# Second sixteen-head attention: the products of the context in eight pieces between the first rounds, with an own order of VectorE and GpSimd in those rounds

**Profiler page.** One profiled execution on the slowest core, in us unless ns is written; L12 is line 12 of the kernel. 1 busy time (PEld: TensorE's weight loads), 2 busy tenths in 40 slices (PEclk: granted clock), 3 DMA queues, 4 the chain that ended last, 5 costly groups with the idle time before them and its releaser, 6 DMA issues. The chain is left out here.

```text
span 887.9 us, 21438 instructions
## 1 busy us (share of the span) xinstructions
PE 783.9 (88%) x6551; PEld 589.0 (66%) x6551; DVE 587.2 (66%) x1759; ACT 504.1 (57%) x1364; POOL 417.0 (47%) x736
## 2 busy tenths in 40 slices
PE   8999996998899989999978868999979888679991
PEld 4666663998467867768757644766657646559991
DVE  8899983444567777878755557899947636643333
ACT  3677772775267757567635623777753333246662
POOL 5467764001535546565363346665236605534541
PEclk9999996999999999999999985899999877779996
DMA  9999941331000000000005510000000431122215
GB/s 312 384 406 403 276 202 44 93 94 48 14 13 14 16 17 23 17 27 14 14 28 122 144 44 24 19 20 21 1 1 1 126 90 35 44 59 69 70 50 158
DMA packets 69998, 78.97 MB, mean 89 GB/s; under 512 B 13184, under 2 KB 59408, under 8 KB 69632
## 3 DMA queue, kind: packets, MB, share of 16 engines
q1 hardware_dynamic: 57392, 61.17, 21.3%
q0 software_dynamic: 6368, 13.38, 5.0%
q10 hardware_dynamic: 6128, 3.06, 1.2%
HBM read 31.61 MB, written 45.96 MB: 87 GB/s over the span
## 5 line engine op out<-in xcount | busy, mean ns | idle before, releaser
L341 POOL DMA_INDIRECT routed_region<-routed_lines,line_slots x96 | 95.8, 997 | 46.9 <-DVE line_slots L308 23.5
L1499 PE MATMUL banks<-exps,work 128*128 128x128 f32 x718 | 104.5, 281 | 10.5 <-ACT exps L1559 7.3
L1499 PEld LDWEIGHTS banks<-exps,work 128*128 128x128 f32 x718 | 89.8, 191 | 17.0 <-ACT exps L1559 13.0
L864 ACT ACTIVATE probs_keymajor<-banks 128x512 f32<-128x512 f32 x128 | 69.9, 595 | 39.0 <-PE banks L639 39.0
L735 DVE TENSOR_REDUCE small<-banks 128x8 f32<-128x1024 f32 x64 | 77.6, 1212 | 6.5 <-PE banks L603 4.3
L603 PE MATMUL banks<-work 32*128 32x512 f32 x256 | 77.1, 680 | 3.2 <-DVE exps L744 3.2
L279 POOL TENSOR_TENSOR small<-small,half_and_eps 128x1 f32<-128x1 f32 x128 | 73.7, 575 | 10.1
L744 DVE TENSOR_TENSOR exps<-banks,small 128x1024 f32<-128x1024 f32 x64 | 77.7, 1215 | 0.3
L373 POOL DMA_INDIRECT late_results<-routed_region,line_slots x64 | 63.9, 999 | 24.8 <-issue 23.7
L639 PE MATMUL banks<-consts,exps 128*128 128x128 f32 x512 | 71.9, 286 | 1.6 <-ACT work L895 1.1
L639 PEld LDWEIGHTS banks<-consts,exps 128*128 128x128 f32 x512 | 58.5, 147 | 20.3 <-issue 13.7
(11 more groups left out here) (278 smaller groups left out, 1851.5 us busy)
## 6 DMA issues: line engine op xcount, KB each, us to landing
routed_region<-mid SPq DMA_DIRECT2D x52, 528.0 KB, 6.4
exps<-routed_region SPq DMA_DIRECT2D x125, 66.0 KB, 2.0
weights_f<-in_weights_f SPq DMA_DIRECT2D x1, 4096.0 KB
routed_region<-work SPq DMA_DIRECT2D x63, 64.0 KB, 1.8
weights_f<-in_weights_f SPq DMA_DIRECT2D x3, 1024.0 KB, 11.0
shifted_rows<-work SPq DMA_DIRECT2D x16, 128.0 KB, 1.7
work<-expert_results SPq DMA_DIRECT2D x8, 256.0 KB, 4.6
routed_region<-routed_lines,line_slots POOLq DMA_INDIRECT x96
```

Of the source, the lines that this page charges most:

```text
L341: nc.gpsimd.indirect_dma_start(k.regions[layer % 2], bass.IndirectOffsetOnAxis(k.slots[:, b, j:j + 1], 0), k.line[:, b % LINES, j, :], Non ...
L864: nc.scalar.activation(k.pT[:, g * 512:(g + 1) * 512], bank[:, PT + g % 2, :], ACT.Copy).then_inc(s.pT, 1)
L1499: last = nc.tensor.matmul(bank[:, 2 + m % 4, i * T:(i + 1) * T], tile.weights[:, m % COPIES, i * 128:(i + 1) * 128], tile.gotT[:, m % 2, : ...
```

**Starting point.**

- time, median of 3 runs: 890.29 us (881.05 to 892.78)
- profiled execution: 889.74 us, span 887.9 us, granted clock 0.93
- busy share of the span: PE 88%, DVE 66%, ACT 57%, POOL 47%
- products of the context ahead of the rounds: L928 x32 from 517.00 to 523.2, L932 x8 from 523.05 to 526.65
- VectorE, bias of the values (L938): 0.69 us, x4, the last at 523.49
- ScalarE, copy of the keys (L944): 0.69 us, x4, the last at 526.69
- TensorE, first transpose of a round (L667): 527.48
- GpSimd, a deviation (L277, L279): 0.20 and 0.57 us
- GpSimd, spreading the keys of a piece (L819): 1.03 us
- VectorE, maximum (L735) and shift (L744), two of each for a piece: 1.2 us each; the first maximum at 536.30
- query projection (L700), piece by piece: 528.15, 532.17, 540.90, 549.62, 560.37; later one every 6.70 us

**Reference program.**

```python
x = x + tanh(g_ffn[1])   * _L1_ffn_ref(...)            # experts; their results are added at the start of layer 2's attention
x = x + tanh(g_xattn[2]) * _L2_xattn_ref(_layernorm(x), ctx, ...)
...
x = x + tanh(g_xattn[3]) * _L3_xattn_ref(_layernorm(x), ctx, ctx, ...)

def _L2_xattn_ref(x_q, x_kv, ...):                     # H = 16, DH = 8
    q = x_q @ W_q.T + b_q;  k = x_kv @ W_k.T + b_k;  v = x_kv @ W_v.T + b_v
    attn = softmax(qh @ kh^T / sqrt(DH))
    return (attn @ vh) @ W_out.T + b_out

def _L3_xattn_ref(queries, keys, values, ...):
    k = keys @ Wk + bk                                 # keys3 of the kernel
    v = values @ Wv + bv                               # values3 of the kernel
    ...
```

**Patch.**

`context_steps` also hands out its pieces one by one. TensorE makes three of the four value products before its first round ends, and the fourth value product and the four key products in rounds 1 and 2, each when a bank is free again. Only banks 4, 5 and 7 are used, so the banks of the scores (0 to 3) and bank 6 are not touched. `done` is waited for in round 2, before the third transpose. VectorE adds the bias of the values in rounds 0, 1 and 2, after `stats_in`, and ScalarE copies the keys in rounds 1 and 2. In its rounds up to 3 VectorE takes the maxima and the first shift ahead of `norm_in` and `stats_in`. In its rounds up to 2 GpSimd takes `dev_in` and `spread_keys` ahead of `fetched`; before, `fetched` came first in each round. From then on both go on in the old order. The amount of work is unchanged.

```diff
-def walk(eng, stages):
+def walk(eng, stages, early=(), until=0):
 
     lags = [lag for _, lag in stages]
     for t in range(min(lags), max(lags) + B):
-        for stage, lag in stages:
+        for stage, lag in early if t < until else stages:
             if 0 <= t - lag < B:
                 stage(t - lag, (t - lag) % 2)
...
-        products, add_bias, copy_keys, done = context_steps(nc, k, s, ld, "wk3", "b3k", "wv3", "b3v", k.keys3, k.values3,
-                                                            (0, 1, 2, 3, 4, 5, 7, 6))
+        _, _, _, done, ahead = context_steps(nc, k, s, ld, "wk3", "b3k", "wv3", "b3v", k.keys3, k.values3,
+                                             (4, 5, 7, 4, 5, 7, 4, 5))
...
+            def ahead_products(b, sl):
+                if b == 0:
+                    for q in range(3):
+                        ahead.value(pe, q)
+                if b == 1:
+                    pe.wait_ge(s.ahead_v_out, 1)
+                    ahead.value(pe, 3)
+                    pe.wait_ge(s.ahead_v_out, 2)
+                    ahead.key(pe, 0)
+                if b == 2:
+                    pe.wait_ge(s.ahead_v_out, 3)
+                    ahead.key(pe, 1)
+                    pe.wait_ge(s.ahead_v_out, 4)
+                    ahead.key(pe, 2)
+                    pe.wait_ge(s.ahead_k_out, 1)
+                    ahead.key(pe, 3)
+                    done(pe)
+
             if project:
                 pe.wait_ge(ld.weights[4], 16)
-                products(pe)
-                done(pe)
...
             walk(pe, [(out_T, 5), (scores(0), 2), (qkv, 1), (out, 5), (pv, 4), (scores(2), 2),
-                  (probs(0), 3), (output_transpose, 4), (probs(2), 3), (in_T, 0)]
+                  (probs(0), 3), (output_transpose, 4), (probs(2), 3), (ahead_products, 0), (in_T, 0)]
...
-            if project:
-                add_bias(dve)
-            else:
+            if not project:
                 first_load.lines(dve)
+
+            def ahead_biased(b, sl):
+                for q in ((0,), (1, 2), (3,))[b] if b < 3 else ():
+                    ahead.biased(dve, q)
...
-            walk(dve, [(shift(1), 4), (norm_in, 1), (stats_in, 0), (maximum(0), 3), (add, 6), (shift(0), 3),
-                  (maximum(1), 3), (divide, 5)]
-                 if project else
+            steady = ([(shift(1), 4), (norm_in, 1), (stats_in, 0), (maximum(0), 3), (add, 6), (shift(0), 3),
+                       (maximum(1), 3), (divide, 5)]
+                      if project else
...
-            if not project:
+            if project:
+                walk(dve, steady, [(maximum(0), 3), (shift(0), 3), (maximum(1), 3), (norm_in, 1), (stats_in, 0),
+                                   (ahead_biased, 0)], 4)
+            else:
+                walk(dve, steady)
                 then.vector(dve)
...
-            walk(pool, [(fetched, -1), (dev_in, 0), (spread_values, 3), (spread_keys, 1), (bias, 4)]
-                 if project else
+            steady = ([(fetched, -1), (dev_in, 0), (spread_values, 3), (spread_keys, 1), (bias, 4)]
+                      if project else
...
+            if project:
+                walk(pool, steady, [(dev_in, 0), (spread_keys, 1), (fetched, -1)], 3)
+            else:
+                walk(pool, steady)
                 then.gpsimd(pool)
...
+            def ahead_copied(b, sl):
+                for q in ((), (0,), (1, 2, 3))[b] if b < 3 else ():
+                    ahead.copied(act, q)
+
-            if project:
-                copy_keys(act)
-            else:
+            if not project:
                 first_load.scalar(act)
                 first_load.copy_context(act, 0)
-            walk(act, [(queries, 1), (outputs, 4), (probs_out, 3), (in_T, 0), (out_T, 4), (exps, 2)]
+            walk(act, [(queries, 1), (outputs, 4), (probs_out, 3), (ahead_copied, 0), (in_T, 0), (out_T, 4), (exps, 2)]
                  if project else
```

More of the change, by code:

```diff
@@ L922, in context_steps, with value_product, key_product @@
     bank = k.bank
+    def value_product(pe, q):
+        for b in range(4 * q, 4 * q + 4):
+            last = nc.tensor.matmul(bank[:, banks[q], (b % 4) * T:(b % 4 + 1) * T], k.ctxT[:, b, :], k.w[value_weight],
+                                    start=True, stop=True)
+        last.then_inc(s.ahead_v, 1)
+    def key_product(pe, q):
+        nc.tensor.matmul(bank[:, banks[4 + q], :], k.w[key_weight], k.ctxT[:, 4 * q:4 * q + 4, :],
+                         start=True, stop=True).then_inc(s.ahead_k, 1)
     def products(pe):
@@ L926, in products, with value_bias_added, key_copied @@
         for q in range(4):
[L927 to L930, removed]
+            value_product(pe, q)
         for q in range(4):
-            nc.tensor.matmul(bank[:, banks[4 + q], :], k.w[key_weight], k.ctxT[:, 4 * q:4 * q + 4, :],
-                             start=True, stop=True).then_inc(s.ahead_k, 1)
+            key_product(pe, q)
+    def value_bias_added(dve, q):
+        dve.wait_ge(s.ahead_v, q + 1)
+        nc.vector.tensor_tensor(values[:, 4 * q:4 * q + 4, :], split(bank[:, banks[q], :], T),
+                                over(k.rows[value_bias], 4, 1), ALU.add).then_inc(s.ahead_v_out, 1)
     def add_bias(dve):
         for q in range(4):
-            dve.wait_ge(s.ahead_v, q + 1)
-            nc.vector.tensor_tensor(values[:, 4 * q:4 * q + 4, :], split(bank[:, banks[q], :], T),
-                                    over(k.rows[value_bias], 4, 1), ALU.add).then_inc(s.ahead_v_out, 1)
+            value_bias_added(dve, q)
+    def key_copied(act, q):
+        act.wait_ge(s.ahead_k, q + 1)
+        nc.scalar.activation(keys[:, 4 * q:4 * q + 4, :].rearrange("p b t -> p (b t)"), bank[:, banks[4 + q], :],
+                             ACT.Identity, bias=k.cols[key_bias]).then_inc(s.ahead_k_out, 1)
     def copy_keys(act):
         for q in range(4):
-            act.wait_ge(s.ahead_k, q + 1)
-            nc.scalar.activation(keys[:, 4 * q:4 * q + 4, :].rearrange("p b t -> p (b t)"), bank[:, banks[4 + q], :],
-                                 ACT.Identity, bias=k.cols[key_bias]).then_inc(s.ahead_k_out, 1)
+            key_copied(act, q)
     def done(pe):
@@ L949, in done @@
         pe.wait_ge(s.ahead_k_out, 4)
-    return products, add_bias, copy_keys, done
+    pieces = Core()
+    pieces.value, pieces.key, pieces.biased, pieces.copied = value_product, key_product, value_bias_added, key_copied
+    return products, add_bias, copy_keys, done, pieces
 AHEAD = "ahead_v ahead_k ahead_v_out ahead_k_out"
@@ L996, in latent_attention @@
     ahead_names(sems, "a1", s)
-    products, add_bias, copy_keys, done = context_steps(nc, k, s, ld, "wk2", "b_k", "wv2", "b_v", k.keys2, k.values2,
+    products, add_bias, copy_keys, done, _ = context_steps(nc, k, s, ld, "wk2", "b_k", "wv2", "b_v", k.keys2, k.values2,
                                                         (4, 5, 7, 0, 1, 2, 3, 6))
```

**After the run.** Change in run time: +0.85%.

The changed kernel takes 893.03 us (median of 17 runs, 890.00 to 900.32). The kernel before, timed beside it, takes 884.78 us (17 runs, 880.87 to 892.78). The ratio is 1.0085 with a 95% interval of 1.0054 to 1.0117: slower by about 7.5 us, between 4.8 and 10.4 (the two medians alone lie 8.25 us apart).

What follows compares the result with a forecast made beforehand. VectorE was taken to set the pace once the pipeline is full, GpSimd in the first rounds. The sum was 890.3 + 4.4 = 894.7 us, given as 894.5 us, range 886 to 901 us.

Steps and rivals of the forecast that it cites:

- The rate of the first rounds: First rounds of the stage: gather and use no longer overlap, so each piece takes about 7.2 us instead of 4.4.
- The earlier start: Start of the stage: with the context's products moved away, first statistics start near 522, two microseconds earlier.
- The first exponential: End of the stage's front: the first exponential, at 541.17 before, starts 4.4 us later, the earlier start already included.
- The clock: TensorE, half clock without a gap from 541 to 560 before: the same low stretch expected, only shifted.
- The rival that the spread products would keep the full clock and save the time: TensorE's spread work keeps 2.4 GHz, VectorE's idle 1.1 and 4.1 us come back: 889.5 us; no separate chance given.
- The size: Whole kernel: nothing behind the first exponential is shortened, so the 4.4 us loss stays on 890.3 us, giving 894.7 us.

Runs made afterwards that it cites:

- second traces of both kernels: Both kernels profiled once more, unchanged: the one before took 885.35 us (stage 132.5 us), the changed one 889.92 us (stage 137.8 us).

**Why the prediction of a small loss was right in its mechanism and too small in its size.**

The main cause of the measured outcome is the order of GpSimd in the first three rounds. It issues the gather of the next piece behind the deviation of the present one. VectorE then waits for four gathers, 12.8 us in all, where the trace before shows no such wait. Three of them, 9.3 us, come from that order; the very first (3.6 us) is there in the kernel with the gathers first as well (3.9 us), since VectorE has nothing else to do at the start. At the first exponential the order costs 7.4 us (28.2 us after the first product of the context, against 20.8 with the gathers first), and the other parts of the change give back 3.0 to 3.3. With the gathers put first again and all else of the change kept, the kernel took 882.67 us instead of 893.03 and was faster than the kernel before (ratio 0.9959, 0.9935 to 0.9982). With GpSimd's new order as the only change it took 898.74 us (ratio 1.0163, 1.0132 to 1.0195).

Point by point:

- **The rate of the first rounds.** The prediction said that gather and use would no longer overlap, and that a piece would take 7.2 us instead of 4.4. The traces show 7.3 us with the change and 7.3 to 7.4 with GpSimd's order alone. Its terms (two issues, landing, adding and statistics, deviation, keys) held, though they add up to 7.1 and not to 7.2: landing took 1.6 us where it had 1.8, and adding with statistics 1.4 where it had 1.2. The Trainium skill, page "DMA: Bandwidth & Descriptors", section on the anatomy of one DMA on the GpSimd path, gives a fixed cost of about 2.0 us for each. The trace agrees only roughly: it has 2.6 us from the start of the second issue (525.57) to the first use (528.15), 0.95 us of it the issue itself.
- **The earlier start.** The prediction said that the first statistics could start two microseconds earlier with the context's products moved off the start. They did: the first gathered piece is taken 4.9 us after the first product instead of 7.1 and 6.8 in the two traces before.
- **The first exponential.** Predicted 4.4 us later; measured 4.1 us later in one pair of traces (28.2 against 24.1) and 4.4 us in the other (28.2 against 23.8).
- **The clock.** The prediction took it that TensorE's gapless half-clock stretch of some 17 us would come again, only shifted. This step missed. The stretch was 18.5 us in the first trace before and about 12 us in the first trace of the changed kernel, and second traces of both kernels show it almost gone: clock 0.87 and VectorE busy for 16.95 of 17.40 us in the kernel before, and full clock from about 549 on, 33 us after the first product, in the changed one. It belongs to neither code. It hid part of the loss: the stage was 2.4 us longer in the first pair of traces and 5.3 us in the second. Both first traces had a long stretch and none of the six taken later had one, so something that lasted over several executions may have set it; no run tests that. The page "TensorE: Matmul & The Clock Gate" of the Trainium skill says in Part 1 that the number of slow matmuls at a kernel's start varies from run to run of the same kernel. Here the half clock varied so too, but in the middle of a kernel.
- **The rival that the spread products would keep the full clock and save the time.** It did not come about. In the first trace of the changed kernel the clock was full from 548.0 to 551.4, while TensorE was busy for 1.8 of 3.4 us, then at half until about 566. In the second trace it was full about 5 us after the first exponential, but so it was in the second trace of the kernel before, and the stage of the changed kernel was still 5.3 us longer. What the rival wanted to win, VectorE's idle time of 5.2 us, came back in both kernels alike.
- **The size.** Predicted 4.4 us on the time of 890.3 us, thus 894.7, given as 894.5 with a range of 886 to 901. The time of 893.03 us lies close to that, in part by luck, for the base was too high: with more runs the kernel before takes 884.78 us, so the real loss is 7.5 us (4.8 to 10.4). The mis-sized terms are the base, 5.5 us too high, and the loss, about 3 us too small, and more than half of the first is cancelled by the second. Of the loss, 4.1 to 4.4 us are shown by the traces at the first exponential, and up to 5.3 us at the end of the stage. The same holds for GpSimd's order alone: 10.2 to 10.5 us at the first exponential, 12.1 in the stage (against the second trace before), some 14 us in the time by the ratio. Where the last two or three microseconds arise is not settled. The starts of the stage lie between 516.2 and 523.2 us in eight traces whose instructions ahead of it are the same, and what follows the stage took 230 to 234 us in them, so single traces do not resolve it.

The other two parts of the change cost nothing that can be measured. VectorE's own order alone gave a ratio of 0.9988 (0.9958 to 1.0019), the pieces of the products alone 1.0010 (0.9980 to 1.0040). Both together with the old gathers gave the 0.9959, a small gain. Together they bring the first exponential from 24.1 us (23.8 in the second trace) to 20.8 us.

**What to carry to other kernels.**

In a pipeline that is being filled, an engine that both issues gathers and works on what they bring must issue the next gather before it waits for the present piece. Otherwise issue, landing and use add up, as they did in these first rounds: 7.3 us a piece here, instead of 4.4. When an own order is written for the first rounds, look for each loop from one engine's wait back to itself, and count what was in flight at the same time before. Take the base from more than three runs, and do not build on a half-clock stretch that one trace shows: profile the unchanged kernel twice.

**What the runs showed of the hardware.**

Identical code of the kernel before had TensorE at half clock, busy without a gap, for 18.5 us behind its first exponential in one execution, and for about 5 us in another (clock 0.87 over the 17.4 us behind it). With it went 6.1 us of the stage, more than the 2.4 to 5.3 us by which the change lengthened it. TensorE's idle time ahead was nearly the same in both, 6.9 and 6.8 us between the first product and the first exponential. The changed kernel varied in the same way, with a stage of 141.0 and 137.8 us.
